# Row turns straight after the column sums of Wq, a last step and a last store in two halves, and new orders on every engine

**Profiler page.** How to read it: one execution, slowest core, us unless ns; L and a number is a source line. 1 busy time by engine, 2 the same in 40 slices (tenths; PEclk the granted TensorE clock), 3 DMA queues, 4 the chain that set the end, 5 groups by cost and what they waited for, 6 DMA issues and landing times.

```text
span 293.1 us, 7361 instructions; the slowest of 8 cores (292.2 to 293.1 us)
## 1 busy us (share of the span) xinstructions
PE 278.8 (95%) x1938; PEld 263.0 (90%) x1938; DVE 227.5 (78%) x619; ACT 122.1 (42%) x282; POOL 169.7 (58%) x334
## 2 busy tenths in 40 slices
PE   8899999899999999999999999999999999999992
PEld 7799769899999999998998999999999887699871
DVE  1787668899896787897786886788887697886664
ACT  2466865733325315405215205204131586664341
POOL 2468987789878768845845844545211108570173
PEclk9999999999999999999999999999999999999998
DMA  7997021000000000000000000000000000010111
GB/s 132 311 343 226 9 68 78 0 3 2 0 3 2 1 2 1 2 1 0 3 0 4 0 0 3 2 1 1 2 0 3 1 0 2 1 38 1 38 37 37
DMA packets 4440, 9.98 MB, mean 34 GB/s; under 512 B 688, under 2 KB 1840, under 8 KB 4272
## 3 DMA queue, kind: packets, MB, share of 16 engines
q1 hardware_dynamic: 4400, 9.52, 10.7%
HBM read 8.47 MB, written 1.05 MB: 32 GB/s over the span
## 4 chain that ended last, share of the span: by engine, by line
PE 76%; DVE 11%; issue 7%; POOL 3%; ACT 1%; DVEq 1%; POOLq 0%; ACTq 0%
PE b_X L108 32%; PE b_F L108 14%; PE c_S L108 5%; PE a_qp L108 4%; DVE x L1857 2%; PE c_T L1890 2%; PE c_Y L108 2%; PE a_kvp L615 2%; PE a_qp L657 2%; PE b_X L1513 2%; DVE c_cmax L1821 2%; PE b_X L1515 1%; PE b_X L1514 1%; POOL x L1766 1%; PE a_misc L650 1%
## 5 line engine op out<-in xcount | busy, mean ns | idle before, releaser
L108 PE MATMUL b_X<-w_lo,b_h2T_hi 128*128 128x384 f32 x224 | 71.4, 319 | 0.0
L108 PE MATMUL b_X<-w_hi,b_h2T_hi 128*128 128x384 f32 x224 | 69.1, 309 | 0.0
L108 PE MATMUL b_X<-w_hi,b_h2T_lo 128*128 128x384 f32 x224 | 68.9, 308 | 0.0
L1399 DVE SCALAR_TENSOR_TENSOR b_acc<-b_X,b_mask,b_acc 128x384 f32<-128x384 f32 x112 | 59.2, 546 | 10.4 <-PE b_X L108 8.0
L108 PEld LDWEIGHTS b_X<-w_lo,b_h2T_hi 128*128 128x128 f32 x224 | 42.1, 188 | 1.2 <-issue 0.8
L108 PEld LDWEIGHTS b_X<-w_hi,b_h2T_hi 128*128 128x128 f32 x224 | 42.2, 188 | 0.2
L108 PEld LDWEIGHTS b_X<-w_hi,b_h2T_lo 128*128 128x128 f32 x224 | 42.1, 188 | 0.0
L1766 POOL TENSOR_TENSOR x<-x,c_term 128x256 f32<-128x256 f32 x24 | 17.7, 737 | 21.9 <-ACT c_term L1806 19.1
L1193 ACT ACTIVATE b_expo<-b_gated 128x16 f32<-128x16 f32 x8 | 1.7, 218 | 45.9 <-DVE b_gated L1378 45.9
L1036 POOL TENSOR_TENSOR b_rstd<-b_ve,minus_half 128x2 f32<-128x2 f32 x24 | 17.6, 735 | 3.6
L1034 POOL TENSOR_SCALAR b_ve<-b_mv 128x2 f32<-128x2 f32 x24 | 5.4, 224 | 21.2 <-DVE b_mv L1283 20.1
(11 more groups left out here) (295 smaller groups left out, 873.5 us busy)
## 6 DMA issues: line engine op xcount, KB each, us to landing
raw_early<-Wkvq SPq DMA_DIRECT2D x4, 384.0 KB, 13.0
w_raw<-Wkvq SPq DMA_DIRECT2D x4, 384.0 KB, 16.3
x<-x_in SPq DMA_DIRECT2D x4, 256.0 KB, 5.0
x<-x_in SPq DMA_DIRECT2D x2, 512.0 KB, 7.8
wo_raw<-Wo SPq DMA_DIRECT2D x1, 1024.0 KB, 6.1
out<-x SPq DMA_DIRECT2D x4, 256.0 KB, 2.5
wo_raw<-W SPq DMA_DIRECT2D x1, 512.0 KB, 8.9
a_w_raw<-W SPq DMA_DIRECT2D x1, 512.0 KB, 9.5
```

Source lines behind the costliest of these rows:

```text
L108: last = eng.matmul(out, a, b, start=(begin and i == 0), stop=(end and i == n - 1))
L1399: dve.scalar_tensor_tensor(out=acc[:, b % 2, i, 0:w], in0=expert_bank(k)[:, 0:w], scalar=mask[:, b % 2, i, e:e + 1], in1=acc[:, b % 2, i, ...
```

**Timings so far.**

| what | value |
|---|---|
| measured time, median of 3 runs | 294.74 us (294.62 to 294.79) |
| profiled execution, span of the slowest core (core 3) | 293.1 us; the other cores 292.2 to 293.1 us |
| busy: TensorE matmul, VectorE, GpSimd, ScalarE | 278.8, 227.5, 169.7, 122.1 us |
| waits of TensorE for VectorE's low part of the first rows | 1.4 us, once |
| granted TensorE clock, 5 to 10 us and 285 to 293.1 us | 1.00 and 0.85 |
| centring of Wq on VectorE | 0.69 us from 6.56 us |
| high part of Wq on ScalarE | 0.63 us from 7.34 us |
| last matmul | 0.39 us from 287.40 us |
| a store of 256 KB, median from issue to landing | 2.5 us |

**Task.**

```python
def first(x, Wq, Wm, W1, W2, g1, b1, g2, b2):            # x is already normalised
    q = (x @ Wq).reshape(B, L, 8, 32)
    Q = K = elu(q) + 1.0
    V = q / L
    KV = einsum('nshd,nshv->nhdv', K, V)
    Z = 1.0 / (einsum('nlhd,nhd->nlh', Q, K.sum(axis=1)) + 1e-6)
    msg = (einsum('nlhd,nhdv,nlh->nlhv', Q, KV, Z) * L).reshape(B, L, D) @ Wm
    x = x + (layernorm(msg) * g1 + b1)
    return x + (layernorm(relu(msg @ W1) @ W2) * g2 + b2)

def second(x, sim, gates, q_proj, k_proj, v_proj, o_proj):  # x is already normalised
    logits = unit(x) @ unit(sim) - sigmoid(gates)
    gated = relu(logits)
    mask = gated > 0, or the two largest logits where none is
    routing = softmax(where(mask > 0, gated, -1e9))
    q, k, v = (einsum('tc,ecd,te->td', x, w, mask) for w in (q_proj, k_proj, v_proj))
    attn_out = softmax(causal(q @ k.T / sqrt(128))) @ v
    return einsum('td,edc,te->tc', attn_out, o_proj, mask * routing)

x = x + first(layernorm(x), ...)
x = x + second(layernorm(x), ...)
```

**Patch.** The seven products of ones between the column sums of Wq and the first `turn` are taken out. The column sums go to another PSUM bank (`qp[2]` in place of `misc[0]`), and `turn` no longer waits until VectorE has read them. The last step of the output projection is written as two products of 256 columns, into two banks with a semaphore each, and VectorE starts on the first while the second runs. The last pair of output tiles is stored by two DMAs, one per tile. The order lists of all engines in all stages are new; the lists of stages two and three are shown here only in part.

```diff
@@ -133,22 +133,22 @@
 
 
 PE_FIRST = """turn:0 turn:1 project_q:0 turn:2 turn:3 project_q:1 turn:4 project_q:2 turn:5 project_q:3 turn:6
-    project_q:4 turn:7 project_q:5 values_keys:0 values_keys:1 project_q:6 project_q:7 sim_norms
-    fold_weights:0 values_keys:2 values_keys:3 values_keys:4 fold_weights:1 turn_features values_keys:5
-    values_keys:6 values_keys:7 fold_weights:2 turn_kv den fold_gw:0 fold_gw:1 turn_scaled key_sums fold_g"""
-DVE_FIRST = """centre_wq stats_of:0 moments:0 wq_low low:0 low:1 stats_of:1 stats_of:2 stats_of:3 moments:1 low:2
-    negatives:0 low:3 low:4 stats_of:4 moments:2 moments:3 moments:4 negatives:1 sim_square low:5
-    stats_of:5 stats_of:6 features:0 negatives:2 features:1 moments:5 low:6 negatives:3 moments:6 low:7
-    features:2 negatives:4 stats_of:7 features:3 moments:7 features:4 negatives:5 sim_sum features:5
-    negatives:6 negatives:7 features:6 features:7 w2_low key_column masked_kv key_heads sim_split
+    project_q:4 turn:7 project_q:5 values_keys:0 values_keys:1 project_q:6 values_keys:2 sim_norms
+    fold_weights:0 project_q:7 values_keys:3 fold_weights:1 values_keys:4 values_keys:5 values_keys:6
+    values_keys:7 turn_features fold_weights:2 turn_kv den fold_gw:0 fold_gw:1 turn_scaled key_sums fold_g"""
+DVE_FIRST = """centre_wq stats_of:0 wq_low low:0 stats_of:1 low:1 moments:0 moments:1 stats_of:2 stats_of:3 low:2
+    moments:2 stats_of:4 moments:3 moments:4 low:3 negatives:0 stats_of:5 low:4 stats_of:6 low:5
+    negatives:1 features:0 negatives:2 moments:5 low:6 features:1 features:2 sim_square low:7 moments:6
+    negatives:3 negatives:4 stats_of:7 w2_low sim_sum moments:7 features:3 negatives:5 features:4
+    features:5 negatives:6 negatives:7 features:6 features:7 key_column masked_kv key_heads sim_split
     kvT_copy den scaled_features gw_low:0 gw_low:1 f_low g_low"""
-ACT_FIRST = """wq_high high:0 high:1 high:2 scaled_queries:0 high:3 scaled_queries:1 high:4 exps:0 high:5 high:6
-    exps:1 scaled_queries:2 scaled_queries:3 high:7 exps:2 scaled_queries:4 exps:3 scaled_queries:5 exps:4
-    fold_copy:0 exps:5 scaled_queries:6 scaled_queries:7 exps:6 gate_exp w2_high exps:7 features_turned
-    high_weights:0 base:0 fold_copy:1 fold_copy:2 base:1 gw_high:0 gw_high:1 f_high key_sums g_high"""
-POOL_FIRST = """row_scales:0 order_tables row_scales:1 base_scales:0 base_scales:1 row_scales:2 base_scales:2
-    row_scales:3 row_scales:4 base_scales:3 base_scales:4 row_scales:5 bias_sum row_scales:6 triangle
-    row_scales:7 sim_norm base_scales:5 base_scales:6 key_diagonal:0 base_scales:7 key_diagonal:1 sigmoid"""
+ACT_FIRST = """wq_high high:0 high:1 high:2 scaled_queries:0 high:3 scaled_queries:1 high:4 scaled_queries:2 exps:0
+    high:5 scaled_queries:3 high:6 exps:1 exps:2 high:7 w2_high base:0 scaled_queries:4 scaled_queries:5
+    exps:3 exps:4 fold_copy:0 exps:5 scaled_queries:6 scaled_queries:7 exps:6 exps:7 base:1 features_turned
+    fold_copy:1 gate_exp fold_copy:2 high_weights:0 gw_high:0 gw_high:1 f_high key_sums g_high"""
+POOL_FIRST = """order_tables row_scales:0 base_scales:0 row_scales:1 row_scales:2 row_scales:3 triangle row_scales:4
+    base_scales:1 base_scales:2 bias_sum row_scales:5 base_scales:3 row_scales:6 row_scales:7 sim_norm
+    base_scales:4 base_scales:5 key_diagonal:0 base_scales:6 base_scales:7 key_diagonal:1 sigmoid"""
...
@@ -421,7 +421,7 @@
 
             def centre_wq():
                 dve.wait_ge(wq_sum, 1)
-                dve.scalar_tensor_tensor(out=wq_raw[:, :, :], in0=misc[0][:, 0:C].unsqueeze(1).to_broadcast([P, 2, C]), scalar=-1.0 / C,
+                dve.scalar_tensor_tensor(out=wq_raw[:, :, :], in0=qp[2][:, 0, :].unsqueeze(1).to_broadcast([P, 2, C]), scalar=-1.0 / C,
                                          in1=wq_raw[:, :, :], op0=ALU.mult, op1=ALU.add).then_inc(wq_split, 1)
 
             def wq_low():
@@ -584,8 +584,9 @@
 
                 if u == 0:
                     pe.wait_ge(consts, 16)
-                if u % 2 == 0:
-                    pe.wait_ge(wq_split, 1)
+
+
+
                 pe.wait_ge(rows_in(u), 16)
                 pe.wait_ge(lo_ready.sem, lo_ready.at(u - 2))
                 for half in range(2):
@@ -660,9 +661,9 @@
             keep_warm(7)
             pe.wait_ge(wq_in, 16)
             for half in range(2):
-                last = pe.matmul(misc[0][:, 0:C], ones[:, :], wq_raw[:, half, :], start=(half == 0), stop=(half == 1))
+                last = pe.matmul(qp[2][:, 0, :], ones[:, :], wq_raw[:, half, :], start=(half == 0), stop=(half == 1))
             last.then_inc(wq_sum, 1)
-            keep_warm(7)
+
 
             def turn_kv():
                 pe.wait_ge(ks_steps, 2)
...
-PE_PLAN = """hidden+2:0 hidden+2:1 qk_transpose-1 expert:2 expert:3 expert:4 message+2 expert:5 mlp+2:0
-    h2_transpose+1 expert:6 mlp+2:1 expert:7 expert:8 f_transpose+3 expert:9 expert:10 expert:11
-    expert+1:0 expert:12 expert+1:1 expert:13 expert:14 expert:15"""
...
+PE_PLAN = """hidden+2:0 hidden+2:1 qk_transpose-1 expert:2 expert:3 expert:4 message+2 h2_transpose+1 mlp+2:0
+    mlp+2:1 expert:5 expert:6 expert:7 expert:8 expert:9 expert:10 expert:11 expert+1:0 f_transpose+3
+    expert:12 expert+1:1 expert:13 expert:14 expert:15"""
...
-POOL_ATTEND = """out:1:4 out:0:7 out:2:2 out:1:2 out:1:6 sums:0 out:0:6 out:0:4 out:1:7 out:0:2 split:0 split:1 split:2
-    out:0:1 out:3:7 split:3 out:2:4 out:0:3 out:0:5 out:3:6 out:1:1 out:1:3 out:1:5 sums:1 out:0:0 out:2:1
-    out:2:3 out:1:0 out:2:5 out:2:7 out:3:0 out:2:6 out:3:2 out:3:5 out:3:1 out:3:3 out:3:4 out:2:0"""
...
+POOL_ATTEND = """out:3:3 out:3:6 split:0 out:0:2 out:1:6 out:3:1 out:3:7 out:1:4 split:1 split:2 out:1:2 out:2:4 out:1:0
+    sums:0 out:0:7 out:0:1 split:3 out:0:3 out:0:5 out:3:5 sums:1 out:2:2 out:1:7 out:1:1 out:1:3 out:1:5
+    out:2:1 out:0:4 out:2:3 out:0:0 out:2:7 out:2:5 out:0:6 out:3:0 out:3:2 out:2:6 out:3:4 out:2:0"""
...
@@ -1656,6 +1657,8 @@
         scaled = c.flag("scaled", 2 * len(BY_POOL[0]))
         added = c.flag("added", 2 * len(BY_POOL[0]))
         stored = c.sem("stored")
+        half_done = c.sem("half_done")
+        FINAL = (PAIRS - 1, STEPS - 1)
 
         def probs(s):
 
@@ -1733,13 +1736,17 @@
 
 
         def sync(sp):
-            for p in range(PAIRS):
+            for p in range(PAIRS - 1):
 
                 sp.wait_ge(summed.sem, summed.at(p))
                 first = own_tile(2 * p)
                 own = x1[:, first:first + 4, :].rearrange("p (s two) c -> p s two c", two=2)[:, :, 0, :]
                 sp.dma_start(t["out"][:, 2 * p:2 * p + 2, :], own).then_inc(stored, 16)
-            sp.wait_ge(stored, 16 * PAIRS)
+            for r in (STEPS - 2, STEPS - 1):
+                s = step(PAIRS - 1, r)[0]
+                sp.wait_ge(*reader(PAIRS - 1, r))
+                sp.dma_start(t["out"][:, s:s + 1, :], x1[:, own_tile(s):own_tile(s) + 1, :]).then_inc(stored, 16)
+            sp.wait_ge(stored, 16 * (PAIRS + 1))
 
         def gpsimd(pool):
             def weights(j):
@@ -1853,8 +1860,10 @@
                         dve.wait_ge(added.sem, added.at(p))
                     acc = x1[:, own_tile(s), :]
                     for e in range(2):
+                        if (p, r) == FINAL and e == 1:
+                            dve.wait_ge(half_done, 1)
                         dve.wait_ge(summed.sem, summed.at(p, 2 * BY_VECTOR[p].index(r) + e))
-                        dve.scalar_tensor_tensor(out=acc, in0=out_bank(p, r)[:, e * C:(e + 1) * C],
+                        dve.scalar_tensor_tensor(out=acc, in0=(Y if (p, r) == FINAL and e == 1 else out_bank(p, r))[:, e * C:(e + 1) * C],
                                                  scalar=weight[:, s, 2 * g + e:2 * g + e + 1],
                                                  in1=acc, op0=ALU.mult, op1=ALU.add).then_inc(summed.sem, 1)
 
@@ -1926,8 +1935,14 @@
                     pe.wait_ge(p_lo.sem, p_lo.at(nth(1, SEEN[1] - 1)))
                 w = slice(g * BLOCK, (g + 1) * BLOCK)
                 j, cols = s // TILES, slice(s % TILES * P, (s % TILES + 1) * P)
-                product(pe, out_bank(p, r)[:, :], [((oT_hi[:, j, cols], oT_lo[:, j, cols]), (wo_hi[:, w], wo_lo[:, w]))])\
-                    .then_inc(out_done.sem, 1)
+                if (p, r) != FINAL:
+                    product(pe, out_bank(p, r)[:, :], [((oT_hi[:, j, cols], oT_lo[:, j, cols]), (wo_hi[:, w], wo_lo[:, w]))])\
+                        .then_inc(out_done.sem, 1)
+                    return
+                for bank, signal, e in ((out_bank(p, r), out_done.sem, 0), (Y, half_done, 1)):
+                    part = slice(w.start + e * C, w.start + (e + 1) * C)
+                    product(pe, bank[:, e * C:(e + 1) * C], [((oT_hi[:, j, cols], oT_lo[:, j, cols]), (wo_hi[:, part], wo_lo[:, part]))])\
+                        .then_inc(signal, 1)
 
             def last_turn():
```

(120 more changed lines are left out.)

**Predicted.** The prediction took two short chains, at the start and end, to bound the kernel, with TensorE busy nearly throughout between them. It summed 294.7 - 0.9 (start) - 0.2 (last store) = 293.6 us, range 292.0 to 295.3.

**After the run.** The edit hardly moved the run time (+0.32%).

The changed kernel takes 296.11 us (median of 5 executions) against 294.74 us before; the ratio is 1.0032 (95% interval 1.0017 to 1.0047). The ratio leaves out one slow execution that the median contains (325.85 us, with all cores of one die at a mean clock near 0.82); the other four took 295.00 to 296.61 us. The forecast was 293.6 us, in a range of 292.0 to 295.3. The kernel got slower.

The account below looks back on a forecast made before the run.

Parts of the forecast that it names:

- The first projection begins near 9.85 instead of 10.72: Start of the kernel: without the seven products of ones, the first projection begins 0.9 us earlier.
- The second chain, the split of Wq: Start: the first projection also needs the split Wq, VectorE's low part staying until 8.84, so not all 2.04 us return.
- 6.44 us: Start: time at which the turn was forecast to begin once the seven products of ones are gone.
- What the start gains is carried through: Between start and end: TensorE is busy 278.8 of 293.1 us, so the start's gain lasts if the new orders feed it.
- the strongest way to the other side: TensorE's clock falls in stage one or new lists open 1 to 2 us waits: about 296.0 us; slower, chance 0.18.
- The new lists, counted as zero: Middle: new orders only remove TensorE's few short waits or add some; zero, with an uncertainty of over 1 us.
- Halving the last step shortens nothing: End: VectorE's last step waits for GpSimd's six terms until 289.04 us, so halving it gains nothing on this chain.
- The halved last store, counted as 0.2 us: End: one tile leaves the transfer after 290.28 us; most of its 2.5 us is not data, so 0.2 us gained.

**Why the prediction was wrong.**

**Main cause.** The seven products of ones that were taken out had kept TensorE at work until the first projection could start. With them it had 2.1 to 3.0 us of work between 6.4 and 9.9 us, without them it has 1.4 to 1.8 us, and on some cores, not always the same, the granted clock then falls from 2.4 to 1.2 GHz (1.00 to 0.50) for 3 to 4 us, about when the projections begin. Such a core takes about 2 us more (with the start alone changed, 293.6 to 294.0 us against 291.1 to 292.0). With this one part of the change made on the kernel before (products out, sums in another bank, turns free), it took 295.75 us against 294.73 (ratio 1.0034); with five products of ones put into the gap besides, 294.04 us against 294.77 (ratio 0.9984). The same five products in the changed kernel brought it from a ratio of 1.0032 to 0.9982 (294.06 us against 294.73).

In the changed kernel this fall needs help to make a loss: its cores that keep their clock end near 290 us, and cores that fell near 58 us alone ended at 291.5 to 292.7, still below the 293.1 of the slowest core before. By an estimate from these numbers a core with the first fall alone would end near 292 as well. Core 2, with both, took 293.5 us. In the other three executions that the ratio counts, the slowest core took 293.8 to 295.1 us, and no trace shows which losses it had. That the two ratios 1.0034 and 1.0032 are so alike is thus partly chance.

**"The first projection begins near 9.85 instead of 10.72": right.** It began at 9.79 us on core 0 (10.66 before) and at 9.54 on core 2. The second chain, the split of Wq, did set the start there, as forecast. The turn itself did not begin at 6.44 us everywhere: on core 0 it waited for its rows until 6.94, which cost nothing.

**"What the start gains is carried through": the step that failed.** It holds for a core whose clock stays: six cores ended at 289.7 to 290.5 us, where they had taken 292.2 to 293.1. But the measured time is that of the slowest of eight cores, and in every execution of the changed kernel at least one core took 293.5 us or more. The forecast put this possibility as the strongest way to the other side, at about 296.0 us, which is where the time fell, and gave "slower" a chance of 0.18. That 296.0 fits so well is in part luck: it was given for either the fall or new waits, and core 2 had both. The sum took the products for dead time on the chain, at no cost when they go, though they kept the clock up through the wait behind them. What should have been added up is TensorE's work around that wait (on core 0 from 6.4 to 9.9 us 2.91 us before and 1.79 after). And a fall that spares most cores can still set the time of the slowest of eight: with the start alone changed, 32 of 72 core spans were over 293.25 us, but so was at least one core in each of the nine executions.

By the Trainium skill, "TensorE: Matmul & The Clock Gate", section "What's actually happening", the clock is gated by how busy TensorE has lately been, in two states, and the observation does not start anew with the kernel, so that the same kernel can meet it differently. The traces agree: the clock near 10 us is 1.00 or 0.50, and with the start alone changed a core that waited 2.0 us ahead of its first projection kept its clock, while one that waited 1.5 us lost it.

**The new lists, counted as zero: two effects that nearly cancel on the slowest core.** They saved about 1.2 us in the middle (listed waits of TensorE on core 0 from 60 to 284 us: 4.1 us before, 2.2 after). But they also let VectorE's two additions into x1 meet a GpSimd product near 53 us. On some cores GpSimd starts ahead of the second addition, VectorE's pair takes 1.92 us in place of 0.88, TensorE waits 2.4 us in place of 1.3, and behind that wait the clock can fall to 0.50 as well. With the seven products put back in the changed kernel it took 294.44 us against 294.73: the loss against the kernel before is gone, yet the core that met this wait ended at 292.7 us, and the other seven at 290.4 to 291.3. With the five products in the gap, the kernel with the old lists took 0.9984 of the time before and the one with the new lists 0.9982, so on the slowest core the lists and the halved end gave nothing that these intervals (0.9969 to 0.9999 and 0.9956 to 1.0007) can show. That the net came out near the forecast's zero is luck: two effects cancel that its sum did not have. With the GpSimd product moved, the wait of 2.4 us was gone on all cores; its worth in time could not be settled, since the move opened another wait of 1.3 us and the chip of that run was slower. Nor was the changed kernel run with that wait alone removed and the start left as changed.

**Halving the last step shortens nothing: right. The halved last store, counted as 0.2 us: too small.** The last step still waited for GpSimd's six additions. From the start of these to the end of the span, core 0 took 9.29 us before and 8.64 after, 0.65 us less; up to the end of the last step it took 6.37 and 6.36 us, so the whole gain is the store's.

**What to carry to other kernels.**

Before products that only keep TensorE busy are taken out, sum its work over the stretch that then lies ahead of the next dense phase, on every core; the place to save is the chain, and the products can move into the wait behind it, where they cost little (with them the ratio went from 1.0034 to 0.9984). A kernel on eight cores is timed by its slowest, so read every core's span and clock: here most cores gained over 2 us, and the kernel got slower. When orders are laid out anew, look for VectorE and GpSimd operations that start within half a microsecond of each other, since tiny shifts decide who waits.
